# Layernorm moved into the block that writes x, one block for the attention with 16-dim heads, one block for L3_ffn

## The diff under test

The layernorm block goes, save in front of L0_attn and L3_attn. The block that writes x (`wide_attention`, the new softmax_heads, `divide_and_add`, `add_output`) takes the statistics of each tile of x once it is written, normalises it, transposes it and copies it, and waits for the next sublayer's weights. The loads and the addition of the output bias that stood in the layernorm block move to the first block of the sublayer. The 1/std is taken for one tile at a time, with one column instead of four. In place of the 12 products that fill TensorE's wait in a layernorm block there are 2 ahead of each transposed tile that is not covered.

softmax_heads becomes one block. The stacking of pairs 2 to 7 and the four value products stand among the row scores of the first two pairs; the lag is 2 pairs; the pairs are worked off one after the other in the transposed scores, and p @ v for four heads follows in the odd pairs; the division takes reciprocals of 16 numbers a row in place of 512 and stands, group by group, among the last transposed scores, as does the projection of three of the four groups.

L3_ffn becomes one block: the down products run while VectorE does the router, and the up products follow two chunks behind, into two banks that hold all four tiles. In L2_xattn, the mask is also turned into numbers after 8 products instead of ahead of them.

```diff
+def measure(norm, dve, t, added):
+    net = norm.net
+    dve.wait_ge(added, t + 1)
+    dve.bn_stats(net.stats[:, t, :], norm.x[:, t, :]).then_inc(norm.stats_done, 1)
+    dve.wait_ge(norm.stats_done, t + 1)
+    dve.bn_aggr(net.mv[:, t, :], net.stats[:, t, :]).then_inc(norm.mv_done, 1)
+    dve.wait_ge(norm.mv_done, t + 1)
+    dve.tensor_scalar(net.rstd[:, t:t + 1], net.mv[:, t, 1:2], LN_EPS, None, ALU.add).then_inc(norm.guarded, 1)
+def normalise(norm, dve, t):
+    net = norm.net
+    dve.wait_ge(norm.rstd_done, t + 1)
+    dve.tensor_scalar(norm.xn[:, t, :], norm.x[:, t, :], net.mv[:, t, 0:1], net.rstd[:, t:t + 1],
+                      ALU.subtract, ALU.mult).then_inc(norm.xn_done, 1)
+def low_part(norm, dve, t):
+    dve.wait_ge(norm.high_done, t + 1)
+    dve.tensor_tensor(columns_of(norm, norm.parts[1], t), turned_tile(norm, t), columns_of(norm, norm.parts[0], t).bitcast(F32), ALU.subtract)
+def finish_norm(norm, dve):
+    normalise(norm, dve, NT - 1)
+    if norm.parts:
+        for t in range(NT):
+            low_part(norm, dve, t)
...
+def roots(norm, pool):
+    for t in range(NT):
+        pool.wait_ge(norm.guarded, t + 1)
+        pool.tensor_tensor(norm.net.rstd[:, t:t + 1], norm.net.rstd[:, t:t + 1], norm.net.minus_half[:, 0:1], ALU.pow)\
+            .then_inc(norm.rstd_done, 1)
+def turn_tile(norm, pe, t):
+    pe.wait_ge(norm.xn_done, t + 1)
+    for c in range(NC):
+        mm = pe.transpose(norm.net.psum[:, norm.banks[t], c * P:(c + 1) * P], norm.xn[:, t, c * P:(c + 1) * P], norm.net.ident)
+    mm.then_inc(norm.turned_done, 1)
+def turn_rest(norm, pe, first):
+    for t in range(first, NT):
+        norm.net.keep_warm(pe, WARM_TAIL, bank=norm.banks[NT - 1])
+        turn_tile(norm, pe, t)
+def copy_turned(norm, act):
+    for t in range(NT):
+        act.wait_ge(norm.turned_done, t + 1)
+        if norm.whole:
+            ins = act.activation(columns_of(norm, norm.xc, t), turned_tile(norm, t), ACT.Copy)
+        if norm.parts:
+            ins = act.activation(columns_of(norm, norm.parts[0], t), turned_tile(norm, t), ACT.Copy)
+        ins.then_inc(norm.high_done, 1)
...
+                    if norm is not None and t >= 2:
+                        turn_tile(norm, pe, t - 2)
+                if norm is not None:
+                    turn_rest(norm, pe, NT - 2)
...
+                    if norm is not None:
+                        measure(norm, dve, t, tile_done)
+                        normalise(norm, dve, t) if t < NT - 1 else finish_norm(norm, dve)
...
+def softmax_heads(net, W, x, qsrc, ksrc, scale, causal, guard, norm, start, jobs=None, rope=None):
+    lag, steps = 2, NT
+    tiles = 2 * NT
+    ring = (0, 1, 2)
...
+                def stack(p):
+                    for is_k in range(2):
+                        m, src = 2 * p + is_k, 2 * (p // 4) + is_k
+                        pe.wait_ge(high_done, src + 1)
+                        pe.wait_ge(low_done, max(src, min(m, 3)) + 1)
+                        if m >= 4:
+                            pe.wait_ge(stacked, m - 3)
+                        elif rope:
+                            pe.wait_ge(sin_done, len(table))
+                        for part, parts in enumerate((high, low)):
+                            mm = pe.matmul(net.psum[:, 3 + m % 4, :], net.select[:, 4 * (2 * is_k + part) + p % 4, :], parts[:, src, :],
+                                           start=part == 0, stop=part == 1)
+                        mm.then_inc(placed, 1)
+                def values(t):
+                    if t:
+                        pe.wait_ge(v_copied, t)
+                    for c in range(NC):
+                        mm = pe.matmul(net.psum[:, 7, 0:D], ksrc[:, c, t * P:(t + 1) * P], W["wv"][:, c * D:(c + 1) * D],
+                                       start=c == 0, stop=c == NC - 1)
+                    mm.then_inc(v_done, 1)
...
+                def totals(g):
+                    pe.wait_ge(o_done, g + 1)
+                    if g:
+                        pe.wait_ge(scaled, g)
+                    else:
+                        pe.wait_ge(row_read, turns)
+                    for t in range(NT):
+                        mm = pe.matmul(net.psum[:, 0, 4 * t:4 * t + 4], o[:, g, t * P:(t + 1) * P], net.gather[:, 0:PITCH:8],
+                                       start=True, stop=True)
+                    mm.then_inc(totals_done, 1)
+                def spread_inverse(g):
+                    pe.wait_ge(widened, g + 1)
+                    for t in range(NT):
+                        mm = pe.matmul(net.psum[:, 0, t * P:(t + 1) * P], wide_inverse[:, t, :, :].rearrange("p h d -> p (h d)"),
+                                       net.ident, start=True, stop=True)
+                    mm.then_inc(spread_done, 1)
+                def project(g):
+                    pe.wait_ge(scaled, g + 1)
+                    for t in range(NT):
+                        mm = pe.matmul(net.psum[:, 1 + t // 2, t % 2 * D:(t % 2 + 1) * D], o[:, g, t * P:(t + 1) * P],
+                                       W["wo"][:, g * D:(g + 1) * D], start=g == 0 and t % 2 == 0,
+                                       stop=g == GROUPS - 1 and t % 2 == 1, skip_group_check=True)
+                        if g == GROUPS - 1:
+                            mm.then_inc(out_done, 1)
...
+                stack(0)
+                stack(1)
                 for p in range(PAIRS + lag):
                     for i in range(steps):
                         if p < PAIRS:
                             row_scores(p, i)
+                        if p < 2:
+                            if i % 2 == 0:
+                                stack(2 + 3 * p + i // 2)
+                            else:
+                                values(2 * p + i // 2)
+                            if i == 3:
+                                stack(4 + 3 * p)
                         if p >= lag:
                             n = (p - lag) * steps + i
                             col_scores(n)
-                            if n % 2 and n >= 3:
-                                weigh((n - 3) // 2)
+                            last_p, last_kt = divmod(n - 1, steps)
+                            if n and last_p % 2:
+                                weigh(last_p // 2, last_kt)
                         if 1 <= p <= PAIRS and i == (PUT_AT // 2 - 1 if p < PAIRS else 0):
                             put(p - 1)
-                weigh(units * steps - 1)
+                        if p >= PAIRS:
+                            at = (p - PAIRS) * steps + i
+                            if at in (1, 3, 5):
+                                totals(at // 2)
+                            if at in (2, 4, 6):
+                                spread_inverse(at // 2 - 1)
+                            if at in (3, 5, 7):
+                                project(at // 2 - 1)
+                weigh(GROUPS - 1, steps - 1)
+                totals(GROUPS - 1)
+                spread_inverse(GROUPS - 1)
+                project(GROUPS - 1)
+                turn_rest(norm, pe, 0)
...
+                for g in range(GROUPS):
+                    dve.wait_ge(totals_done, g + 1)
+                    dve.reciprocal(inverse[:, g % 2, :, :], net.psum[:, 0, 0:NT * 4].rearrange("p (t h) -> p t h", t=NT)).then_inc(inverse_done, 1)
+                    dve.wait_ge(inverse_done, g + 1)
+                    dve.tensor_copy(wide_inverse[:, :, :, :].rearrange("p t h d -> p (t h) d"),
+                                    inverse[:, g % 2, :, :].rearrange("p t h -> p (t h)").unsqueeze(2).broadcast_to([P, NT * 4, PITCH]))\
+                       .then_inc(widened, 1)
+                    dve.wait_ge(spread_done, g + 1)
+                    dve.tensor_tensor(o[:, g, :], o[:, g, :], net.psum[:, 0, :], ALU.mult).then_inc(scaled, 1)
+                if start.bias is not None:
+                    dve.wait_ge(bias_done, 1)
+                for t in range(NT):
+                    dve.wait_ge(out_done, t // 2 * 2 + 2)
+                    dve.tensor_tensor(x[:, t, :], x[:, t, :], net.psum[:, 1 + t // 2, t % 2 * D:(t % 2 + 1) * D], ALU.add).then_inc(added, 1)
+                    if t:
+                        normalise(norm, dve, t - 1)
+                    measure(norm, dve, t, added)
+                finish_norm(norm, dve)
...
+                copy_stack(0)
+                copy_stack(1)
+                for p in range(2):
+                    for i in range(steps):
+                        if i % 2 == 0:
+                            copy_stack(2 + 3 * p + i // 2)
+                        else:
+                            copy_values(2 * p + i // 2)
+                        if i == 3:
+                            copy_stack(4 + 3 * p)
+                for n in range(PAIRS * steps):
+                    p, kt = divmod(n, steps)
+                    lo = kt * P if causal else 0
                     act.wait_ge(colscores_done, n + 1)
-                    if n >= buffers:
```

(124 more changed lines are left out.)

498 lines of the change are left out of this document (249 added, 249 removed).

## What the kernel has to compute

```python
def _layernorm(x, axis=-1, eps=1e-05):
    m = jnp.mean(x, axis=axis, keepdims=True)
    v = jnp.var(x, axis=axis, keepdims=True)
    return (x - m) / jnp.sqrt(v + eps)
...
    x = x + _L0_attn_ref(_layernorm(x, axis=-1), L0_attn_w_q, L0_attn_w_k, L0_attn_w_v)
    x = x + _L0_xattn_ref(ctx_1024, ctx_1024, _layernorm(x, axis=-1), L0_xattn_Wv, L0_xattn_Wk, L0_xattn_Wq, L0_xattn_Wo, L0_xattn_bo)
    x = x + _L0_ffn_ref(_layernorm(x, axis=-1), L0_ffn_sim_matrix, L0_ffn_gates, L0_ffn_q_proj, L0_ffn_k_proj, L0_ffn_v_proj, L0_ffn_o_proj)
...
```

```python
def _L3_ffn_ref(x, hasher_w, keys, values_down, values_up, scale):
    import jax, jax.numpy as jnp
    import numpy as np
    TOP_K = 4
    h = jnp.einsum('btd,pd->btp', x, hasher_w)
    sim = jnp.einsum('btp,np->btn', h, keys)
    vals, idx = jax.lax.top_k(sim, TOP_K)
    w = jax.nn.softmax(vals, axis=-1)
    out = jnp.zeros_like(x)
    for k in range(TOP_K):
        ik = idx[..., k]
        vd = values_down[ik]
        vu = values_up[ik]
        proj = jax.nn.silu(jnp.einsum('btd,btdp->btp', x, vd))
        o = jnp.einsum('btp,btpd->btd', proj, vu)
        out = out + o * w[..., k:k + 1]
    return x + out * scale
```

## Baseline

| | |
|---|---|
| median of 3 runs | 4220.63 us (4219.37 to 4225.47) |
| profiled execution | 4219.39 us, span 4217.6 us |
| mean granted TensorE clock | 0.892 of full speed |
| PE / PEld busy | 3372.7 us (80%) / 2170.9 us (51%) |
| DVE busy | 2078.1 us (49%) |
| ACT busy | 1146.6 us (27%) |
| POOL busy | 401.5 us (10%) |
| DMA | 209.29 MB, 49 GB/s over the span |

### Profiler output for the unedited kernel

How to read it: one execution, slowest core, us unless ns; L and a number is a source line. 1 busy time by engine, 2 the same in 40 slices (tenths; PEclk the granted TensorE clock), 3 DMA queues, 4 the chain that set the end, 5 groups by cost and what they waited for, 6 DMA issues and landing times. The chain is left out here.

```text
span 4217.6 us, 49409 instructions
## 1 busy us (share of the span) xinstructions
PE 3372.7 (80%) x18289; PEld 2170.9 (51%) x18289; DVE 2078.1 (49%) x4553; ACT 1146.6 (27%) x2199; POOL 401.5 (10%) x381
## 2 busy tenths in 40 slices
PE   4778799678869967887986778798595888878888
PEld 3364555436455544655454455544594454554545
DVE  3665446465555556555555655555112535444253
ACT  1413225141222514122341312243131213112121
POOL 0010101010010101001010100101102000010100
PEclk9888899888989978898997889899797898989989
DMA  4000100200010020001001000100683110202011
GB/s 167 13 13 21 64 11 1 87 13 13 21 64 11 8 81 13 13 21 64 11 28 60 13 13 28 57 11 30 248 304 113 52 42 1 85 8 85 8 52 39
DMA packets 53212, 209.29 MB, mean 50 GB/s; under 512 B 4976, under 2 KB 37616, under 8 KB 41328
## 3 DMA queue, kind: packets, MB, share of 16 engines
q1 hardware_dynamic: 48128, 198.85, 12.6%
q0 software_dynamic: 1536, 4.20, 0.3%
q10 hardware_dynamic: 3312, 3.02, 0.2%
HBM read 186.89 MB, written 19.16 MB: 49 GB/s over the span
## 5 line engine op out<-in xcount | busy, mean ns | idle before, releaser
L641 DVE TENSOR_REDUCE nmax<-psum 128x1 f32<-128x512 f32 (+3 forms) x768 | 392.1, 552 | 133.7 <-PE psum L577 91.3
L683 ACT ACTIVATE probs<-psum 128x1024 f32<-128x1024 f32 (+3 forms) x384 | 304.4, 814 | 429.2 <-PE psum L605 290.1
L108 PE MATMUL psum<-select 128*128 128x512 f32 x1016 | 280.9, 431 | 83.0 <-PEq L120 83.0
L572 PE MATMUL psum<-ks,qs 64*128 64x512 f32 (+3 forms) x768 | 212.0, 548 | 139.6 <-DVE nmax L641 123.7
L108 PEld LDWEIGHTS psum<-select 128*128 128x128 f32 x1016 | 206.4, 209 | 157.2 <-issue 113.4
L316 ACT ACTIVATE xc<-psum 128x256 f32<-128x256 f32 x152 | 54.4, 389 | 813.2 <-PE psum L309 813.2
L265 POOL TENSOR_SCALAR rstd<-mean_var 128x4 f32<-128x4 f32 x48 | 11.0, 229 | 2416.8 <-DVE mean_var L290 2416.8
L572 PEld LDWEIGHTS psum<-ks,qs 64*128 64x128 f32 x768 | 89.2, 228 | 288.3 <-DVE nmax L641 267.6
L1488 ACT ACTIVATE exps<-exps,nmax 128x512 f32<-128x512 f32 x256 | 183.4, 717 | 71.4 <-DVE nmax L1434 70.9
L1434 DVE CUSTOM_DVE_ANT_0 exps<-psum,mrows 128x512 f32<-128x512 f32 x256 | 166.1, 689 | 67.8 <-PE psum L1381 64.5
L600 PE MATMUL psum<-qs,ks 64*128 64x512 f32 (+3 forms) x768 | 164.4, 434 | 7.8 <-ACT probs L683 7.8
(11 more groups left out here) (371 smaller groups left out, 6678.9 us busy)
## 6 DMA issues: line engine op xcount, KB each, us to landing
arena<-in_w SPq DMA_DIRECT2D x23, 1028.0 KB, 5.0
arena<-in_w SPq DMA_DIRECT2D x23, 1024.0 KB, 5.2
arena<-in_pack_L_ffn SPq DMA_DIRECT2D x4, 5184.5 KB, 15.2
arena<-in_pack_L_xattn SPq DMA_DIRECT2D x4, 4744.0 KB, 13.9
arena<-in_pack_L_ffn SPq DMA_DIRECT2D x4, 4120.0 KB, 12.9
arena<-in_pack_L_attn SPq DMA_DIRECT2D x5, 2432.0 KB, 9.1
arena<-in_pack_L_attn SPq DMA_DIRECT2D x9, 1280.0 KB, 5.5
arena<-ternary SPq DMA_DIRECT2D x4, 2056.0 KB, 7.8
```

Source lines behind the costliest of these rows:

```text
L108: pe.matmul(self.psum[:, bank, :], self.select[:, 0, :], self.select[:, 0:BANK // P, :], start=True, stop=True)
L572: mm = pe.matmul(net.psum[:, bank_of(s + j), 0:w], qs[half, p, qt * P:(qt + 1) * P], ks[half, p, 0:w], start=True, stop=not causal)
L641: dve.tensor_reduce(nmax[:, p, qt, n % 2:n % 2 + 1], net.psum[:, bank_of(s), 0:w], AX.X, ALU.max, negate=True).then_inc(row_read, 1)
L683: act.activation(probs[:, n % buffers, :, lo:T], net.psum[:, first:first + 2, lo:T], ACT.Exp, scale=scale)\
```

## Timing with the edit

New time over old: 0.972, so faster.

The changed kernel takes 4102.32 us (median of 4 runs, 4096.88 to 4108.26) against 4220.0 us. The ratio is 0.972 with a 95% interval of 0.9705 to 0.9734: 118 us faster, where 270 us were forecast, and outside the range of 3850 to 4040 us.

The account below looks back on a forecast made before the run. No single engine was taken to bound the kernel; touched stretches were bound by serial chains at block edges and a stage's one busy engine. Savings of 85, 125 and 60 us sum to 270, giving 3950 us; 3850 to 4040, 8 times in 10.

Parts of the forecast that it names:

- L3_ffn in one block: L3_ffn, 4 times: the router's 17 us runs beside down products; 15 us a batch, 60 us in all.
- The attention with 16-dim heads in one block: 16-dim heads, 12 times: stacking and division blocks shrink, part is given back; 10 to 11 us net each, 125 us.
- what it saves: 16-dim heads: stacking block 21.0 to about 10 us, division block 16.4 to about 7; about 20 us.
- what it gives back: 16-dim heads: PE-bound first pairs, bunched p @ v, three projections in the tail; of about 20 us, 10 to 11 kept.
- the row scores' clock of 0.61: Row-score stage, PE busy 8.07 of 16.0 us: keeping the clock full in such stages was a way below 3900 us.
- The layernorm in the block that writes x: Layernorms: about 3 us saved in each of 24 sublayers, 1 us in each of 16, about 85 us in all.
- only the last tile's chain is left: Layernorm in the writer's block: 6.2 us from last write of x to last copy of xc falls to an estimated 3.

## Afterwards

### Why the prediction was wrong

The kernel became 118 us faster (ratio 0.972), not 270 us. Of the three gains the prediction counted, one was right (60 us), one was three times too large (125 us, measured 37), and one came out as a loss (85 us, measured -15). So 88 us are missing in the attention block and 100 us in the layernorm's move; some 30 us of small gains that were not counted stand against them.

**L3_ffn in one block: right.** The prediction gave it 15 us a batch, 60 us in all, because the router's 17 us would run beside TensorE's down products. The interval of the sublayer, from its xc to the next, fell from 94.3 to 79.2 us, and TensorE is busy 63.55 of 65.3 us in the last batch. That is about 60 us, half of what was won. It is read from the two traces; L3_ffn was not put back alone.

**The attention with 16-dim heads in one block: what it saves was right, what it gives back was too small.** The prediction had the head (the stacking ahead of the scores) and the division save about 20 us in each of 12 blocks and kept 10 to 11 of them, 125 us. With the three blocks put back the kernel took 4139.6 us, so the one block is worth 37 us, 3.1 us a block. Read in L1_attn, batch 1, from the moment xc is ready (a put adds the row maxima, negated, to q; o is p @ v; "x" are the writes of x):

```
us                     first row max   last put   last o   first x   last x   next xc
before                      22.2         71.7       81.5     95.9      97.6     104.4
after                       10.1         63.1       86.3     93.1      98.3     101.8
division behind it all      10.1         63.0       71.0     90.6      95.9      99.6
filling in the tail         10.1         66.1       87.1     92.1      97.3     101.1
```

The head gives 12.1 us, and from the last o to the first write of x it is 6.8 us instead of 14.4, 7.6 less: 19.7 us, as counted. But the row-score stage, with the stacking in it, takes back 3.5, and the stretch from the last put to the last o grows from 9.8 to 23.2 us, by 13.4 (at the full clock, with filling products, it was 21.0 us, so most of this is not the clock). So 17 us are given back, not 9 to 10. The step that failed is this term: the prediction named it, but let a stretch that had TensorE busy 8.34 of 9.8 us take the division and the projection of three groups for a few us. From the last put to the first write of x it is 30.0 us now, 24.2 before, and TensorE is busy 26.9 of the 30.0: work moved from one stretch that TensorE fills into another buys nothing. With all four divisions put behind the last p @ v instead, the kernel took 4116.6 us, only 14 us (1.2 us a block) more, which its spread of 30 us hardly tells from nothing. The new form of the division is also the dearer one: standing alone it takes 19.6 us (20.8 in three batches of four) where the old one took 14.4. The 3.36 us reciprocal of 512 numbers a row that it avoids is bought with four rounds of sums of 4 columns, 1.0 us of TensorE each.

**The granted clock was not in the sum, and its low stretches moved.** The prediction named the row scores' clock of 0.61 as a way to a time below 3900 us. But VectorE was busy 12.62 of 16.0 us there and TensorE 8.07, so the low clock had probably cost little before. After, it is low in the tail as well, where it never was before, and there TensorE sets the pace. Three stretches in the kernel after, at the fall of the clock in L1_attn (windows; columns: stretch, length, busy us of PE, PEld, DVE, ACT and POOL, granted clock, DMA share, GB/s):

```profile
1078.00:1080.00 2.00, 1.51 (x19) 0.84 (x19) 1.04 (x3) 1.36 (x2) 0.00 (x0) 1.00 0.00 0
1080.00:1082.00 2.00, 1.72 (x15) 1.41 (x16) 0.68 (x2) 1.47 (x3) 0.00 (x0) 0.81 0.00 0
1082.00:1084.00 2.00, 2.00 (x10) 1.78 (x10) 0.06 (x1) 0.18 (x1) 0.00 (x0) 0.50 0.00 0
```

and what TensorE did there (three rows of the timeline of PE: the first sums, of 4 columns, the spreading of the first 1/sum, of 128, and the first projection, of 256):

```profile
1079.99 1.03 PE L713 MATMUL psum<-consts,o 128*128 128x4 f32 x8 [0.37 <-DVE qs L801]
1081.83 2.07 PE L720 MATMUL psum<-consts,wide_inverse 128*128 128x128 f32 x8 [0.28 <-DVE wide_inverse L824]
1086.47 3.76 PE L727 MATMUL psum<-arena,o 128*128 128x256 f32 x8
```

The clock goes from 2.4 to 1.2 GHz (1.00 to 0.50) just behind the first sums and stays there for some 10 us; the projection's eight entries take 3.76 us in it and 1.97 us at the full clock. Seventeen filling products in each tail, 8 of them ahead of the first sums, kept the clock at 1.00 and brought the kernel to 4087.5 us, 15 us less, their own time paid. The mean clock over the kernel is 0.892 before (in the profiled execution) and 0.891 after: some of TensorE's idle time went, the low clock did not. The Trainium skill, "TensorE: Matmul & The Clock Gate", section "What's actually happening", says that the array's clock is set by how busy it has been recently. This case agrees: the clock fell behind eight 4-column products, shown as busy for 1.03 us with a wait of 0.37 us ahead of them, and with eight 512-column products ahead of these it stayed up.

**The layernorm in the block that writes x: worth nothing by itself, and a loss with 2 filling products.** The prediction gave the move 85 us: 3 us in 24 sublayers where x comes tile by tile, 1 us in 16 where the four tiles come together. The 3 us are real, 5.82 to 2.85 us from the last write of x to the last copy of xc. But with all 40 layernorms put back into blocks of their own, the rest of the change kept, the kernel took 4087.5 us, 15 us less than with the change. The own blocks also bring their 12 filling products back, and the mean granted clock was 0.905 with them against 0.891. With the move kept and 6 filling products instead of 2 ahead of each waiting transposition, the kernel took 4080.2 us at 0.903, 7 us less than with own blocks, and the intervals of these two overlap. So at like clocks the move is worth about nothing. The step that failed was the count "only the last tile's chain is left": in the trace every tile's add, statistics, wait for GpSimd's 1/std and normalising stand on VectorE between two writes of x. In L1_xattn that made the distance of the tiles 2.27 us where TensorE gives one in 0.86, so the last write came 4.2 us later and the chain behind it ended only 3 us sooner. In the writers of L0_attn and L3_xattn the distance went from about 1.7 and 2.2 to 3.1 us, since VectorE also copies the transposed probabilities there. In the 16 where the four tiles come together the chain does not fit in either: in L1_attn, batch 1, the first to the last write of x take 5.2 us where they took 1.7, which is 3.5 us later for a chain that is 3.3 us shorter, the bias's 0.95 us included. Where TensorE needs as long for a tile or nearly so (the x writes stood 3.46 us apart in L0_ffn before, 1.92 in L1_ffn) the move pays: L0_ffn's interval is 10.7 us shorter over four batches with the move than with a block of its own, L1_ffn's 6.0 and L2_xattn's 3.3 (11.0 where both start at the full clock). With own blocks only behind L0_attn, L1_xattn, L2_attn and L3_xattn the kernel took 4065.4 us, 37 us less than with the change and the best of all. But only 18 us of that stand in the four sublayers, and L3_xattn has none of it (169.2 against 168.3 us over four batches); 23 us stand in L0_xattn and L2_xattn, whose code did not change and which now run less at the low clock. The place of the four layernorms and their 12 filling products were not tried apart.

A part of that loss, perhaps all of it, is the clock. The old block held 12 filling products; the change has 2 ahead of each waiting transposition. L1_xattn then started at 0.50 (the window of its first 6 us, columns as above; its start before ran at 1.00):

```profile
409.00:415.00 6.00, 5.50 (x7) 2.43 (x8) 0.75 (x1) 0.20 (x1) 2.34 (x1) 0.50 0.79 282
```

With 6 products instead of 2 the kernel took 4080.2 us, 22 us less than the change, and L1_xattn had no low clock left.

**What else moved.** L3_xattn is 3.6 us longer a batch, and stays so with its layernorm in its own block (42.3 us, before 38.6). The key mask's load is why. It was there 11.4 to 11.6 us after xc before, and 15.2 to 16.3 us after it in every kernel with the change, also in those where L3_xattn started at the full clock. Two rows of DVE, first before, then after: the wait for it grew from 2.18 to 4.39 us. That the load stands behind the next weights' load, now issued in the same sublayer, is read from the order of the issues and was not tried alone.

```profile
3359.23 0.43 DVE L1951 TENSOR_SCALAR keep<-raw 128x512 f32<-128x512 uint8 x1 [2.18 <-DMA raw<-in_key_mask]
```

```profile
3304.78 0.43 DVE L2199 TENSOR_SCALAR keep<-raw 128x512 f32<-128x512 uint8 x1 [4.39 <-DMA raw<-in_key_mask]
```

Small gains that the prediction did not count make up the rest: a layernorm block in which GpSimd added the bias took 6.76 to 6.84 us instead of 5.82, so taking the bias out is worth some 0.95 us in each of 16, 15 us (an estimate from these durations); and L2_xattn's interval is 3.5 us a batch shorter than before even with the layernorm in its own block (168.1 against 171.6), 14 us. That is mostly the clock and not the mask's later conversion, for which TensorE did not wait. Its first eight products before, at the low clock (rows of PE), and with the own block:

```profile
1307.83 3.75 PE L1536 MATMUL psum<-xc,arena 128*128 128x512 f32 x4 [1.44 <-PEq L120]
1311.37 2.94 PE L1536 MATMUL psum<-cc,arena 128*128 128x512 f32 x4
```

```profile
1272.17 1.95 PE L1881 MATMUL psum<-xc,arena 128*128 128x512 f32 x4 [0.77 <-PEq L121]
1273.96 1.88 PE L1881 MATMUL psum<-cc,arena 128*128 128x512 f32 x4
```

They take 6.48 and 3.67 us, and they start 0.98 and 0.31 us after xc: 3.5 us together. All amounts together: 60 (L3_ffn) + 37 (one block) - 15 (layernorm's move) + 15 (bias) + 14 (L2_xattn) = 111 of 118 us. The parts are not independent. L0_xattn, whose code is the same in the change and in the kernel with four own blocks, took 431.4 and 416.0 us over four batches, with the time at the low clock down from 75 to 41 us. So the single amounts carry 10 to 15 us of uncertainty from where the clock happens to fall, and a part of the 37 and perhaps all of the 15 us is of that kind.

### What to carry to other kernels

Work that is pulled forward into a loop costs each turn of the loop what its engine needs for it, waits included; compare that with the distance at which the bound engine delivers (here 2.27 us against 0.86 us), not only with the chain behind the last turn. Before moving work into another stage, read that stage's busy time of the engine that the work needs: the tail had TensorE busy 8.34 of 9.8 us, so it had no room. A low granted clock costs only where TensorE sets the pace (L3_xattn, which waits for the key mask, gained nothing from a start at the full clock), and a change that makes TensorE set the pace of a stage also makes its clock matter. When a change takes filling products away with the block that held them, test the two apart: the move looked like a loss of 15 us, and 4 more filling products at each transposition gave back 22.

### What the runs showed of the hardware

The 1/std on GpSimd (a power) takes 551 ns for one column and 1037 ns for four, so four tiles one by one cost 2.2 us of GpSimd instead of 1.04. Eight 128x4 products took 1.03 us at the full clock and 1.84 us at the low one, and at the full clock the loads of their weights took 0.97 us. Eight of 128 columns, with as long a load, took 1.16 us, so 32 times the columns cost only 0.1 us more. In 9 of the 12 tails of the 16-dim heads the clock fell within 4 us of the first sums, and in 10 of the 12 within 4 us of the last group's; in the kernel before it fell in none of its 12 tails.
